# Causal attention with a learned bias on one core: output products spread over five runs, with two banks for scores and three for turned probabilities

### What is the reference?

```python
xn = ln(x, g_norm)                                    # (8, 512, 512)
q = l2norm((xn @ Wq) per head) * q_scale              # 16 heads of 64
k, v = split(xn @ Wkv); k = l2norm(k) * k_scale       # one head, shared
k, v = [null_k; k], [null_v; v]                       # from cond_64
sim = q @ k.T * 8 + rel_pos_bias(w0, b0, g0, w1, b1, g1, w2, b2)
sim = where(causal and mask, sim, -max)
out = softmax(sim) @ v                                # (8, 16, 512, 64)
x = x + ln(out.reshape(8, 512, 1024) @ Wout, g_out)
```

### What does the change do?

The bank of scores goes from three to two, and turned probabilities get three; the five groups of a pair go to banks 0, 1, 2, 0, 1. `ot_hi` and `ot_lo` get four more places: in every other batch pairs 0 to 3 write to the spare ones, so pair outputs 0 to 3 of one batch don't overwrite those of the batch before. A run has four filler places, every long product is cut into two halves (the second has a `+`), and the output products stand in runs 0 to 3 instead of in run 0 alone, with the finishing of their rows and the stores reaching run 4. The order of the steps and the steps at which DVE, ACT and POOL do their parts are set anew. The loop holds two batches instead of one. In the lead-in the second layer of the bias network begins one run earlier.

```diff
+SPARE = 4
 HEADSLOTS = 4
 GROUPS = 5
-SBANKS = 3
+
+
+PT_BANK, PT_NUMBER, PT_PER = [0, 1, 2, 0, 1], [0, 0, 0, 1, 1], [2, 2, 1]
+SBANKS = 2
...
-ORDER = [('qk', 0), ('qk', 1), ('fill', 0), ('qk', 2), ('pt', 0), ('qk', 3), ('pt', 1), ('qk', 4),
-         ('fill', 1), ('qk', 5), ('pt', 2), ('qk', 6), ('pt', 3), ('qk', 7), ('qt', 0), ('fill', 2),
-         ('pt', 4), ('pv', 0), ('pv', 1), ('pv', 2)]
+ORDER = [('qk', 0), ('qk', 1), ('fill', 0), ('pt', 0), ('qk', 2), ('qk', 3), ('pt', 1), ('qk', 4),
+         ('fill', 1), ('qk', 5), ('pt', 2), ('qk', 6), ('fill', 2), ('qk', 7), ('pt', 3), ('qt', 0),
+         ('fill', 3), ('pv', 0), ('pt', 4), ('pv', 1), ('pv', 2)]
 STEPS = len(ORDER)
+FILLS = 4
 TILE_OF = [(0, 3), (0, 2), (0, 1), (0, 0), (1, 3), (1, 2), (1, 1), (1, 0)]
 
 
 FILL = {
-    0: [[('c', 0, -1)], [('c', 1, -1)], [('c', 2, -1), ('c', 3, -1)]],
-    1: [[('q1', 1, 0)], [('q1', 2, 0)], []],
-    2: [[('q1', 3, 0)], [], [('xt', 0, 1)]],
-    3: [[('xt', 1, 1)], [], [('xt', 2, 1), ('xt', 3, 1)]],
-    4: [[('nul', 0, 1), ('kv', 0, 1), ('nn', 0, 1)], [('q0', 0, 1)], [('kvn', 0, 1)]],
-    5: [[('q0', 1, 1)], [('q0', 2, 1)], []],
-    6: [[('q0', 3, 1)], [], []],
-    7: [[], [('pnt', 0, 0)], [('q1', 0, 1)]],
+    0: [[], [('c', 0, -1)], [], [('c+', 0, -1)]],
+    1: [[('q1', 1, 0), ('q1+', 1, 0)], [('q1', 2, 0), ('q1+', 2, 0)], [('c', 1, -1), ('c+', 1, -1)], []],
+    2: [[('q1', 3, 0), ('q1+', 3, 0)], [('c', 2, -1)], [('c+', 2, -1)], [('xt', 0, 1)]],
+    3: [[('xt', 1, 1)], [('c', 3, -1)], [('c+', 3, -1)], [('xt', 2, 1), ('xt', 3, 1)]],
+    4: [[('nul', 0, 1), ('kv', 0, 1), ('nul+', 0, 1), ('kv+', 0, 1), ('nn', 0, 1)], [('q0', 0, 1), ('q0+', 0, 1)], [], [('kvn', 0, 1)]],
+    5: [[('q0', 1, 1), ('q0+', 1, 1)], [('q0', 2, 1), ('q0+', 2, 1)], [], [('q0', 3, 1), ('q0+', 3, 1)]],
+    6: [[], [], [], []],
+    7: [[], [('pnt', 0, 0)], [('q1', 0, 1)], [('q1+', 0, 1)]],
...
-DN_AT, PN_AT, DEN_AT, RR_AT, NORM_AT = [5, 10], [5, 17], [5, 15], [9, 18], [9, 19]
-
-QA_AT, QB_AT = 13, 14
-
-PTS_AT = [3, 6, 10, 10, 14]
-OH_AT, OL_AT = 19, 19
+DN_AT = [5, 10]
+PN_AT = [5, 18]
+DEN_AT = [5, 14]
+RR_AT = [8, 19]
+NORM_AT = [9, 18]
+PTS_AT = [3, 6, 10, 10, 15]
 PT_BY_DVE = (1, 2)
-
+QA_AT = 15
+QB_AT = 17
+OH_AT = 19
+OL_AT = 20
+X_IN_RUN = {3: (3,), 2: (2,)}
+
+STORE_RUN = (0, 2, 3, 4)
+LAST_RUN = STORE_RUN[T - 1]
...
+def place_of(p, odd):
+
+
+    return PAIRS + p if odd and p < SPARE else p
...
-        ot_hi = sb("ot_hi", [P, PAIRS, N], F32R)
-        ot_lo = sb("ot_lo", [P, PAIRS, N], F32R)
+        ot_hi = sb("ot_hi", [P, PAIRS + SPARE, N], F32R)
+        ot_lo = sb("ot_lo", [P, PAIRS + SPARE, N], F32R)
...
-        ps_pt = [pb(f"ps_pt{i}", [P, N]) for i in range(2)]
+        ps_pt = [pb(f"ps_pt{i}", [P, N]) for i in range(3)]
...
+        def group_drained(eng, b, p, g, done):
+
+
+            k = PT_BANK[g]
+            wait(eng, pt_drained[k], at(b, PT_PER[k] * PAIRS, PT_PER[k] * p + PT_NUMBER[g] + done))
...
-            def products(bank, pairs):
-
-                for i, (lhs, rhs) in enumerate(pairs):
-                    mm = pe.matmul(bank, lhs, rhs, start=i == 0, stop=i == len(pairs) - 1)
+            def products(bank, pairs, part):
+
+
+                n = len(pairs) // 2
+                for i in range(part * n, part * n + n):
+                    mm = pe.matmul(bank, *pairs[i], start=i == 0, stop=i == 2 * n - 1)
                 return mm
...
                 n = GROUPS * p + g
                 pe.wait_ge(normed, at(b, H, 2 * p + 1 + max(h for h, _, _ in GROUP[g])))
-                wait(pe, pt_drained[n % 2], at(b, 20, n // 2))
+                group_drained(pe, b, p, g, 0)
                 for h, kb_, col in GROUP[g]:
                     for t in range(kb_, T):
                         at_ = S_AT[t] + (t - kb_) * P
-                        mm = pe.transpose(ps_pt[n % 2][:, col + (t - kb_) * P:col + (t - kb_ + 1) * P],
+                        mm = pe.transpose(ps_pt[PT_BANK[g]][:, col + (t - kb_) * P:col + (t - kb_ + 1) * P],
                                           pr[:, slot(p, h), at_:at_ + P], ident[:])
                 mm.then_inc(pt_ps, 1)
 
             def weigh_values(b, p, s):
-                n = GROUPS * p + PV_NEEDS[s]
-                for m in range(max(0, n - 1), n + 1):
-                    pe.wait_ge(pt_drained[m % 2], at(b, 20, m // 2 + 1))
+                for g in range(PV_NEEDS[s] - 2, PV_NEEDS[s] + 1):
+                    group_drained(pe, b, p, g, 1)
                 if s == 0:
...
-            def project_out(b, t):
-                bank = claim(pe, b, "c", t)
+            def project_out(b, t, part, odd):
                 rows = slice(t * P, (t + 1) * P)
-                if t == 0:
-                    pe.wait_ge(o_drained, at(b, PAIRS, PAIRS - 1))
-                    drained(pe, b, "pnt", 0)
-                pe.matmul(bank[:], pnt[:, rows], nvw[:], start=True, stop=False)
-                for q in range(PAIRS):
-                    if t == 0 and q == PAIRS - 1:
-                        pe.wait_ge(o_drained, at(b, PAIRS, PAIRS))
+                if part == 0:
+                    claim(pe, b, "c", t)
+                    if t == 0:
+                        pe.wait_ge(o_drained, at(b, PAIRS, PAIRS // 2))
+                bank, _ = bank_of(b, "c", t)
+                for q in range(part * PAIRS // 2, (part + 1) * PAIRS // 2):
+                    if t == 0 and q >= PAIRS // 2:
+                        pe.wait_ge(o_drained, at(b, PAIRS, q + 1))
                     for o, w in ((ot_hi, wo_hi), (ot_hi, wo_lo), (ot_lo, wo_hi)):
-                        mm = pe.matmul(bank[:], o[:, q, rows], w[:, q, :], start=False, stop=q == PAIRS - 1 and o is ot_lo)
-                mm.then_inc(c_ps, 1)
-
-            def fill(name, i, b):
+                        pe.matmul(bank[:], o[:, place_of(q, odd), rows], w[:, q, :], start=q == 0 and w is wo_hi and o is ot_hi, stop=False)
+                if part:
+                    if t == 0:
+                        drained(pe, b, "pnt", 0)
+                    pe.matmul(bank[:], pnt[:, rows], nvw[:], start=False, stop=True).then_inc(c_ps, 1)
...
                     if step == OH_AT and exists(b):
                         act.wait_ge(pv_done, at(b, 3 * PAIRS, 3 * p + 3))
-                        if p == 0:
+                        if p == SPARE:
                             wait(act, c_ps, at(b, T, 0))
-                        act.activation(ot_hi[:, p, :], ps_o[:], ACT.Copy).then_inc(oh_made, 1)
+                        act.activation(ot_hi[:, place_of(p, odd), :], ps_o[:], ACT.Copy).then_inc(oh_made, 1)
                     for f in stages(ACT_STAGES, b, p, step):
...
```

More of the change, by code:

```diff
@@ L71 @@
-    7: [[], [('pnt', 0, 0)], [('q1', 0, 1)]],
[8 rows of a table added]
 }
 DVE_STAGES = {
[5 rows of a table removed]
+    ('kvn', 0): [1, 6],
+    ('nn', 0): [2],
+    ('pnt', 0): [3],
+    ('q0+', 0): [0, 8, 11],
+    ('q0+', 1): [1, 5, 10],
+    ('q0+', 2): [-1, 5, 7],
+    ('q0+', 3): [-1, 5, 7],
+    ('q1+', 0): [-3, 6, 10],
+    ('q1+', 1): [1, 6, 10],
+    ('q1+', 2): [1, 6, 9],
+    ('q1+', 3): [3, 5, 7],
+    ('xt', 0): [-13, -7, 3],
+    ('xt', 1): [-8, -5, 4],
+    ('xt', 2): [-13, -8, 2],
+    ('xt', 3): [-12, -7, 2],
+    ('c+', 0): [1, 2],
@@ L81 @@
+    ('c+', 1): [2, 4],
+    ('c+', 2): [1, 3],
+    ('c+', 3): [1, 3],
 }
 ACT_STAGES = {
[3 rows of a table removed]
+    ('kv+', 0): [-1],
+    ('nul+', 0): [-1],
+    ('kvn', 0): [0],
+    ('pnt', 0): [-2],
+    ('xt', 0): [4],
+    ('xt', 1): [2],
+    ('xt', 2): [-2],
+    ('xt', 3): [2],
+    ('q0+', 0): [0, 10],
+    ('q0+', 1): [-2, 6],
+    ('q0+', 2): [-2, 4],
+    ('q0+', 3): [-2, 5],
+    ('q1+', 0): [-2, 8],
+    ('q1+', 1): [-4, 4],
+    ('q1+', 2): [-3, 7],
+    ('q1+', 3): [-1, 5],
 }
 POOL_STAGES = {
[3 rows of a table removed]
-}
-DN_AT, PN_AT, DEN_AT, RR_AT, NORM_AT = [5, 10], [5, 17], [5, 15], [9, 18], [9, 19]
@@ L95 @@
-QA_AT, QB_AT = 13, 14
-PTS_AT = [3, 6, 10, 10, 14]
-OH_AT, OL_AT = 19, 19
-PT_BY_DVE = (1, 2)
+    ('kvn', 0): [1],
+    ('xt', 0): [-8],
+    ('xt', 1): [-8],
+    ('xt', 2): [-16],
+    ('xt', 3): [-8],
+    ('c+', 0): [0],
+    ('c+', 1): [0],
+    ('c+', 2): [1],
+    ('c+', 3): [1],
+    ('q0+', 0): [1, 7],
+    ('q0+', 1): [1, 6],
+    ('q0+', 2): [1, 7],
+    ('q0+', 3): [2, 5],
+    ('q1+', 0): [2, 3],
+    ('q1+', 1): [2, 3],
+    ('q1+', 2): [0, 7],
+    ('q1+', 3): [-1, 4],
+}
+DN_AT = [5, 10]
@@ L102, in exists @@
+PN_AT = [5, 18]
[3 more added lines that the diff above has]
+PTS_AT = [3, 6, 10, 10, 15]
+PT_BY_DVE = (1, 2)
+QA_AT = 15
[5 more added lines that the diff above has]
+LAST_RUN = STORE_RUN[T - 1]
+NET, KV_WEIGHTS = (3, 4, 5), 4
 def exists(b):
@@ L132, in stages @@
 def stages(lags, b, p, step):
-    for d in (-1, 0, 1):
-        for k in range(3):
+    for d in (-2, -1, 0, 1):
+        for k in range(FILLS):
             for name, i, batch in fillers(b, p + d, k):
@@ L138, in stages, with batch @@
```

(168 more changed lines are left out.)

16 lines of the change are left out of this document (7 added, 9 removed), and 11 rows, old and new, of tables (ACT_STAGES, DVE_STAGES, POOL_STAGES).

### What did one profiled run look like?

The page is one execution under the profiler, slowest core; times in us unless marked ns, Lnnn a source line. Parts: engine busy times, 40 slices in busy tenths (PEclk is TensorE's granted clock), DMA queues, the critical chain, the costliest instruction groups (busy, mean ns, idle before and its releaser), DMA issues.

```text
span 1209.9 us, 21419 instructions
## 1 busy us (share of the span) xinstructions
PE 1008.2 (83%) x5472; PEld 677.9 (56%) x5472; DVE 798.8 (66%) x2118; ACT 598.7 (49%) x1657; POOL 646.8 (53%) x1255
## 2 busy tenths in 40 slices
PE   0665879899888979898888978898897979899778
PEld 0342446576565746575465755566565755567446
DVE  7644586856676576765767576766767576776763
ACT  4242565644555255543556255553557255553670
POOL 5222575745575374644556364754657364754760
PEclk9877899999898988899799989899799998999999
DMA  5103222222313232123313132132222223132311
GB/s 178 44 18 88 70 70 53 53 71 86 80 44 80 72 95 53 46 69 96 79 27 93 47 98 51 44 96 79 70 53 57 83 71 78 44 87 70 79 44 53
DMA packets 104369, 83.72 MB, mean 69 GB/s; under 512 B 72248, under 2 KB 72768, under 8 KB 104272
## 3 DMA queue, kind: packets, MB, share of 16 engines
q1 hardware_dynamic: 104272, 82.78, 26.3%
HBM read 57.56 MB, written 8.43 MB: 55 GB/s over the span
## 4 chain that ended last, share of the span: by engine, by line
PE 47%; POOL 16%; issue 15%; DVE 13%; ACT 6%; DMA 2%; DVEq 1%; ACTq 0%; POOLq 0%; SPq 0%
PE ps_g L666 12%; PE ps_o L644 10%; PE ps_g L565 10%; POOL pr L945 8%; PE ps_pt L629 5%; POOL rq L875 4%; PE ps_s L619 3%; DVE qss L1122 2%; PE ps_s L620 2%; DVE pr L1189 2%; PE ps_g L559 2%; ACT pr L832 2%; ACT qsq L799 2%; DVE pts L1232 1%; DVE qf L1132 1%
## 5 line engine op out<-in xcount | busy, mean ns | idle before, releaser
L832 ACT ACTIVATE pr<-pr,mn 128x512 f32<-128x512 f32 (+3 forms) x512 | 283.7, 555 | 280.2 <-DVE mn L1189 279.5
L945 POOL TENSOR_TENSOR pr<-pr,rr 128x128 f32<-128x128 f32 (+3 forms) x512 | 362.8, 739 | 0.0
L1189 DVE CUSTOM_DVE_ANT_0 pr<-ps_s,tb,nsn 128x512 f32<-128x512 f32 (+3 forms) x512 | 266.5, 545 | 106.5 <-PE ps_s L620 99.4
L629 PE MATMUL ps_pt<-ident,pr 128*128 128x128 f32 x1280 | 206.7, 288 | 88.7 <-DVE pts L1232 61.2
L629 PEld LDWEIGHTS ps_pt<-ident,pr 128*128 128x128 f32 x1280 | 153.7, 148 | 119.0 <-issue 73.1
L644 PE MATMUL ps_o<-pts,v 128*64 128x512 f32 (+3 forms) x1024 | 188.3, 509 | 0.0
L619 PE MATMUL ps_s<-ka,qa 128*128 128x512 f16 (+3 forms) x512 | 156.9, 306 | 26.4 <-DVE mn L1189 20.4
L875 POOL TENSOR_TENSOR rq<-qssg,half 128x8 f32<-128x8 f32 x64 | 106.8, 1669 | 127.3 <-DVE qssg L1125 127.3
L855 ACT ACTIVATE pts<-ps_pt 128x512 f32<-128x512 f32 x192 | 112.0, 583 | 119.2 <-PE ps_o L644 117.4
L620 PE MATMUL ps_s<-kb,qb 65*128 65x512 f16 (+3 forms) x512 | 154.9, 304 | 0.0
L644 PEld LDWEIGHTS ps_o<-pts,v 128*64 128x64 f32 x1024 | 72.2, 156 | 100.9 <-issue 95.4
(11 more groups left out here) (143 smaller groups left out, 1499.6 us busy)
## 6 DMA issues: line engine op xcount, KB each, us to landing
tb<-bias_rows SPq DMA_DIRECT2D x64, 512.0 KB, 4.0
xs<-x SPq DMA_DIRECT2D x32, 256.0 KB, 3.9
res<-x SPq DMA_DIRECT2D x32, 256.0 KB, 2.9
out<-res SPq DMA_DIRECT2D x32, 256.0 KB, 2.0
pts<-L_cond_Wq SPq DMA_DIRECT2D x4, 512.0 KB, 5.7
pts<-L_cond_Wout SPq DMA_DIRECT2D x4, 512.0 KB, 3.6
qn<-L_cond_w SPq DMA_DIRECT2D x1, 1024.0 KB, 11.0
qa<-qn SPq DMA_TRANSPOSE x64, 4.5
```

What stands on the lines that cost most here:

```text
L629: mm = pe.transpose(ps_pt[n % 2][:, col + (t - kb_) * P:col + (t - kb_ + 1) * P], pr[:, slot(p, h), at_:at_ + P], ident[:])
L832: act.activation(e, e, ACT.Exp, bias=mn[:, s, t:t + 1], scale=-1.0, accum_out=rs[:, s, t:t + 1]).then_inc(exp_done, 1)
L945: m = pool.tensor_tensor(e, e, rr[:, s, t:t + 1].broadcast_to([P, S_N[t]]), ALU.mult)
L1189: dve.tensor_tensor_reduce(pr[:, s, S_AT[t]:S_AT[t] + S_N[t]], ps_s[i % SBANKS][:, 0:S_N[t]], tb[p % 2][:, h, 0:S_N[t]], 1.0, nsn[:, t, 2 ...
```

### What were the times without the change?

| | before |
|---|---|
| median of 3 runs | 1206.92 us (1205.5 to 1211.3) |
| the profiled execution | 1211.66 us, span 1209.9 us |
| PE busy | 1008.2 us (83%) |
| DVE busy | 798.8 us (66%) |
| POOL busy | 646.8 us (53%) |
| ACT busy | 598.7 us (49%) |
| granted TensorE clock, mean | 0.928 |

### What was predicted before the run?

TensorE was taken to bound the loop, unevenly. Gains of 6.5 and 1.5 us less 2.6 gave 5.4 us a batch, 38 us over seven batches, less some 5: 33 us saved, so 1174 us, range 1138 to 1206.

### What happened to the run time?

The edit cost 2.4% of the run time.

The changed kernel takes 1236.89 us (1232.92 to 1237.59, 4 runs) against 1206.51 us before (1205.5 to 1211.3, 4 runs): a ratio of 1.0237, with a 95% interval of 1.0202 to 1.0272. It is about 30 us slower. The prediction was 1174 us, with a range that ended at 1206.

What follows compares the result with a forecast made beforehand.

Steps and rivals of the forecast that it cites:

- The step that failed: Loop, two score banks: PE's wait for DVE's bias step rises from 1.9 to 4.5 us, a loss of 2.6 a batch.
- The third bank for turned probabilities: Loop, PE's eviction waits of 11.3 us, about one batch: half to two thirds go, a gain of 6.5 us.
- Spreading the output products: Three of four output products, some 17 us a batch, move into runs 1 to 3, between steps where PE waits.
- The clock: Light windows lack 6.8 us of full speed; evener work gives back a fifth to a quarter, 1.5 us a batch.
- The rest of the schedule: Filler stages that now meet a busy DVE and POOL: a loss of some 5 us over the seven batches.
- Lead-in and end: The parts before and after the loop: taken as unchanged.
- The other side: Each late DVE step stalls PE in all 64 runs, 0.6 us a run more: about 1225 us; chance of slower 0.12.

Runs made afterwards that it cites:

- run 0: Not a follow-up: stretch 0 of 0 to 7 in each batch, timed between `ot_lo` writes; median 30.3 us before, 15.9 changed, 14.7 with three score banks.
- run 5: Not a follow-up: stretch 5 of 0 to 7 in each batch; gets one more projection; median 15.8 us before, 20.0 changed, 15.5 with three score banks.
- run 6: Not a follow-up: stretch 6 of 0 to 7 in each batch; loses one projection; median 13.3 us before, 13.7 changed, 12.2 with three score banks.
- run 1: Not a follow-up: stretch 1 of 0 to 7 in each batch; takes in output-product work; median 17.9 us before, 19.6 changed, 18.4 with three score banks.

### Why was the prediction wrong?

**The main cause.** The change is slower because it joins a new schedule with one score bank fewer. With three score banks and two for turned probabilities, and all the rest of the change kept, the kernel took 1154.05 us; as changed it took 1236.89. Taking only the third score bank from the faster one, with one PSUM bank left unused, gave 1237.48 us. So that bank is worth about 83 us in the new schedule. In the old schedule the same swap of banks cost nothing: 1208.44 us against 1210.68 in the same comparison, a ratio of 0.9982 (0.9948 to 1.0015). What in the new schedule makes it need the bank is shown only in part, as told below.

**What the missing bank does.** PE and DVE each work through a fixed list. With two score banks PE may be only two score tiles ahead of DVE's bias step, which reads a tile of scores, adds the bias and frees its bank. In run 5 of one batch of the changed kernel DVE spent 780.29 to 784.28 us on keys and a sum of squares, PE stood 2.41 us before the fifth score tile, and a query projection that needs no scores stood behind it. The projection then ran partly at a granted clock of 0.50, with matmuls of 0.63 us instead of 0.39, DVE waited 3.45 us for its squares, and PE 1.44 us for the next late bias. The Trainium skill, in "TensorE: Matmul & The Clock Gate", Part 1, has the clock granted at two levels, half and full; the windows of 0.50 and 1.00 here agree. With three score banks the same run took 16.0 us instead of 21.0, and over the whole kernel 49.3 us of PE's idle time and 33.0 us of its busy time were gone. Run 5 is the run that gains most, 4.5 us in the median batch. That the other runs lose their time in the same way was not followed instruction by instruction.

**The step that failed.** The prediction took the loss from two score banks as 2.6 us a batch, some 18 us in its seven batches, with PE's wait for this step (the wait for biased scores) rising from 1.9 to 4.5 us in 132 us. That wait rose to 13.4 us, and the bank's price in the new schedule was about 83 us over the kernel. The 11.3 us of eviction waits in the same stretch went entirely, more than the half to two thirds that was forecast, and about as much came back as score waits. Over the whole kernel 87.1 us of the one became 89.0 us more of the other (20.4 to 109.4). The prediction weighed the two waits as if each had its own cause. That both are PE waiting for the same late DVE is the likely reading of this exchange; it is argued from it and was not tried by itself. In the old schedule the swap of banks made the score wait as long, 105.4 us, and cost nothing, so the total of a wait could not have given the price either.

**The third bank for turned probabilities.** The prediction gave it the gain of 6.5 us a batch. It had none: 1237.48 us without it and 1236.89 with it. Beside three score banks there is no PSUM bank left for it, and two are enough there: the turning waited 2.9 us in the whole kernel for a free bank.

**Spreading the output products.** That it helps was right, but the sum had no term of its own for it: it stood in the eviction waits that go and in 1.5 us a batch, some 10 us in all, from the clock. Putting the four products back into run 0 cost 66.4 us with three score banks (1154.05 to 1220.41) and 47.7 us with two (1236.89 to 1284.6). In the first pair 36.5 us of that is PE's idle time and 29.6 us its busy time, in the second 21.2 and 26.3. With three score banks three waits shrank by the spreading: for biased scores from 56.4 to 34.1 us, of the value products for the copies of turned probabilities from 32.3 to 13.2, and of filler work for the normalised rows of x from 32.0 to 17.5.

**The clock.** The forecast was that evener work gives time back. With three score banks it did: PE was busy for 981.6 us instead of 1008.2 in the kernel before. In the change as made it was busy for 1014.6 us, 6.4 us more than before, so none of the forecast 10 us came back.

**The rest of the schedule.** The prediction left it out but for some 5 us for filler stages that meet a busy DVE and POOL. With the products kept together it cost 12.4 us under three score banks (1208.0 to 1220.41) and 76.2 us under two (1208.44 to 1284.6). The spreading gains back 47.7 us of the second number. Some of it is new waits: filler work waited 14.9 us for DVE to finish output rows, where the kernel before has no such wait, and the scores waited 11.3 us for copies of the queries instead of 1.1. They are as large with three score banks (15.6 and 16.0 us), so they are not what makes the change slow. Even a run without filler, at the very end, takes 10.0 us instead of 9.3, and 9.8 to 9.9 with three score banks. Which part of the schedule makes the third score bank matter was not tried and stays open: the order of the steps, the step tables, the products in halves, the loop of two batches. One projection moved from run 6 to run 5, and run 5 grew from 15.8 to 20.0 us; but with three score banks and the same projection it took 15.5, so the projection costs time there only together with the missing bank.

**Lead-in and end.** That they stay as they were held. The first write of `ot_lo` came at 145.9 us instead of 147.2, and from the last one to the end it took 27.7 us instead of 28.3. The loss lies between.

**The other side.** The prediction did name the right mechanism for a slower kernel, two score banks with which each late DVE step stalls PE, and put it at 1225 us within a chance of 0.12 for slower. Its price does not add up: 0.6 us more in each of 64 runs is 38 us, which gives about 1245 us and not 1225. The trace of before could have raised that chance: in a light window DVE was busy for 7.49 of 8.00 us and PE for 5.31, so DVE was the busier engine there, and how far PE may run ahead of it was a price to work out run by run.

### What carries over to other kernels?

When banks move from one use to another, ask which engine is late at the waits that go. If it is the same one that the new, shallower buffer waits for, the wait may only change its name, and what the shallower buffer costs then depends on the rest of the schedule: nothing measurable in the old one here, about 83 us in the new one. A depth that was free to give up in the old schedule must be measured again in the new one, one part at a time.

The Trainium skill, in "Perfetto Trace Analysis", section "Optimizing Tensor Performance", advises rotating independent matmul groups through PSUM banks so that evictions overlap. The new schedule agrees: there a third score bank to rotate through was worth 83.4 us. In the old schedule the same bank was worth nothing that can be told (ratio 1.0006, 0.9983 to 1.0029, without it).

### What was not expected of the hardware?

The same 5472 matmuls took 1014.6 us of PE's busy time in the changed kernel and 981.6 us with three score banks, at mean granted clocks of 0.937 and 0.954. Of the 82.3 us between the spans only 49.3 are idle. But more idle time does not always come with slower matmuls. In the old schedule with two score banks and two for turned probabilities PE was idle for 221.8 us instead of 201.7, and its busy time was 984.6 us instead of 1008.2, at a mean granted clock of 0.954 instead of 0.928. Some 6 us of that is spread of the runs, as the first profile is of the fastest of ten executions and the second of the slowest of four. The clocks of all runs point the same way: 0.940 to 0.954 in ten runs of that kernel, 0.923 to 0.942 in 19 of the kernel before beside them. So in these profiles the bank cost nothing in the sum because 20.1 us of idle time came and 23.6 us of busy time went. What made the clock higher was not tried.

The loop holds two batches, and its later passes start with a stall: run 1 takes 24.6 to 25.1 us at the second and third pass and 19.5 in the other batches. PE's waits have most of it in this line, where PE waits for nothing that the profile shows:

```profile
PE ps_s L711 <- issue: 8.1, 5, 3.7
```

In the kernel before, with one batch in the loop, run 1 takes about 18.0 us where the loop has jumped back and 15.8 elsewhere. Five times 2.2 us and twice about 5.3 us are nearly the same, so this does not explain the result. With three score banks the same two runs take 24.6 and 25.3 us and the other runs 1 some 18.4.
